# Four layers in one launch: the last layer's first bands and loads reordered, one loop written out, grouped-convolution products across images, and a projection in three rounded passes

### What is the reference?

```python
x = x + L0(_gn(x))   # 5x5 window attention, 8 heads                          (prefix a_)
x = x + L1(_gn(x))   # qkv (b_), 5x5 depthwise + 8x8 grouped conv (c_), linear attention (d_)
x = x + L2(_gn(x))   # 7x7 attention of each channel, softmax over 49 taps    (e_)
x = x + L3(_gn(x))   # 3x3 conv, weights mixed from 4 sets for each image     (f_)

# L1, linear attention and projection
kv = jnp.einsum('bgnd,bgne->bgde', k, v)
out = jnp.einsum('bgnd,bgde->bgne', q, kv)
out = out[..., :-1] / (out[..., -1:] + EPS)
return _conv2d(out, w_proj)
# L3
attn = jax.nn.softmax(logits / TEMP, axis=1)
agg_w = jnp.einsum('bko,kocij->bocij', attn, weight)
conv1(xi, wi)        # 3x3, padding 1, for each image
```

### Which lines change?

Stage a takes the statistics of a band three positions later than the add that completes it. Stage c's three runs of 7, 7 and 6 blocks (448, 448 and 384 columns) cross the images; ScalarE copies out two of them, VectorE one. Stage d lays heads out in their natural order, splits the projection's weights and inputs into rounded high and low parts (ScalarE: two copies; GpSimd: a subtraction), projects in three passes, and turns back before it projects. Stage e has its loop written out. Stage f convolves half 0 of bands 0 and 1 before half 1 of either, loads and normalises a band three ahead (was two), and VectorE adds half 0 of a band before it pairs the columns of band g+2.

```diff
 # a: vector, after add
-                if c == TILES - 1:
-                    last.then_inc(band_added, 1)
-                    dve.wait_ge(band_added, n * 2 + t // TILES + 1)
-                    for m in range(HALVES):
-                        last = nc.vector.bn_stats(st[u][:, m, :], xr[u][:, m, :])
                 last.then_inc(added, 1)
...
+                if P % BP == MEASURE_AT and (P > MEASURE_AT or not first):
+                    measure(n, (P - O_LAG - 1) // 2)
 # c
+        RUNS = ((0, 7), (7, 14), (14, 20))
+        OF_ENGINE = ((0, 2), (1,))
...
-                    for b in range(B):
+                    for r, (first, last_) in enumerate(RUNS):
                         for dx in range(K1):
                             for i, (w, x) in enumerate(((w_high, x_high), (w_high, x_low), (w_low, x_high))):
+                                blocks = x[u][:].rearrange("p b k c -> p (b k) c")
-                                                        rhs=x[u][:, b, :, dx:dx + WW],
+                                                        rhs=blocks[:, first:last_, dx:dx + WW],
 # d: gpsimd
+            def split(b, i):
+                j = b * NI + i
+                pool.wait_ge(att_copied, (j + 1) * 2)
+                if j >= 2:
+                    pool.wait_ge(projected, j - 1)
+                nc.gpsimd.tensor_tensor(att_low[j % 2][:], att[j % 2][:], att_high[j % 2][:].bitcast(F32), ALU.subtract)\
+                    .then_inc(att_split, 1)
 # d: tensor
             def project(b, i):
-                pe.wait_ge(att_copied, b * NI + i + 1)
+                pe.wait_ge(att_split, b * NI + i + 1)
                 for m in range(HALVES):
-                    last = nc.tensor.matmul(pp[:, m, :], lhsT=wp[:, st, m * PART:(m + 1) * PART],
-                                            rhs=att[i % 2][:], start=st == 0, stop=st == ST - 1)
+                    for p, (w, a) in enumerate(((wp_high, att_high), (wp_low, att_high), (wp_high, att_low))):
+                        last = nc.tensor.matmul(pp[:, m, :], lhsT=w[:, st, m * PART:(m + 1) * PART], rhs=a[i % 2][:],
+                                                start=st == 0 and p == 0, stop=st == ST - 1 and p == 2)
...
-                    if i:
-                        project(b, i - 1)
-                    elif b:
+                    if i == 0 and b:
                         project(b - 1, NI - 1)
                         ratio(b, 0)
                     back(b, i)
+                    if i:
+                        project(b, i - 1)
 # d: scalar
+                    nc.scalar.activation(att_high[i % 2][:], att_bank[:], ACT.Copy).then_inc(att_copied, 1)
                     nc.scalar.activation(att[i % 2][:], att_bank[:], ACT.Copy).then_inc(att_copied, 1)
 # e: all four engines
-            with eng.Fori(1, NB - 1) as n:
-                band(n)
+            for n in range(NB):
+                for t in range(TPB):
+                    for j in range(NTAP):
+                        step(n, t, j, first=n == 0, final=n == NB - 1)
 # f: sync
-                if g + 2 < NG:
-                    load_band(g + 2)
+                if g + 3 < NG:
+                    load_band(g + 3)
 # f: tensor
+            convolve(0, 0)
+            convolve(1, 0, between=(0, 1), after=6)
+            convolve(0, 1)
+            convolve(1, 1)
 # f: scalar
-                if g + 2 < NG:
-                    normalise(g + 2)
+                if g + 3 < NG:
+                    normalise(g + 3)
 # f: vector
+                if g == 0:
+                    add(1, 0)
+                elif g >= 2:
+                    add(g, 0)
+                if b + 1 < B and r == NBAND - 1:
+                    rest_of_w(b + 1, 0)
                 if g + 2 < NG:
                     pair_columns(g + 2)
...
-                add(g, 0)
-                if b + 1 < B and r == NBAND - 1:
-                    rest_of_w(b + 1, 0)
                 add(g, 1)
```

More of the change, by code:

```diff
@@ L278, in window_attention @@
         MASKS_AT = 2
+        MEASURE_AT = 3
         def areas(x, h):
@@ L658, in add, with measure @@
                         bias[:, 2 * HALVES + m:2 * HALVES + m + 1], res, ALU.add, ALU.add)
-                if c == TILES - 1:
-                    last.then_inc(band_added, 1)
-                    dve.wait_ge(band_added, n * 2 + t // TILES + 1)
-                    for m in range(HALVES):
-                        last = nc.vector.bn_stats(st[u][:, m, :], xr[u][:, m, :])
-                last.then_inc(added, 1)
+                last.then_inc(added, 1)
+            def measure(n, t):
+                u = place(t)[0]
+                dve.wait_ge(added, n * NT + t + 1)
+                for m in range(HALVES):
+                    last = nc.vector.bn_stats(st[u][:, m, :], xr[u][:, m, :])
+                last.then_inc(band_measured, 1)
             def step(n, P, first=False, final=False):
@@ L930, in _ @@
                     pe.wait_ge(w_low_ready, g + 1)
-                    for b in range(B):
-                        pe.wait_ge(copied[b % 2][u], n * (B // 2))
+                    for r, (first, last_) in enumerate(RUNS):
+                        k = int(r not in OF_ENGINE[0])
+                        pe.wait_ge(copied[k][u], n * len(OF_ENGINE[k]))
                         for dx in range(K1):
                             for i, (w, x) in enumerate(((w_high, x_high), (w_high, x_low), (w_low, x_high))):
-                                last = nc.tensor.matmul(pa[:, u, b, 0:NBLK * WW].rearrange("p (k c) -> p k c", c=WW),
+                                blocks = x[u][:].rearrange("p b k c -> p (b k) c")
+                                last = nc.tensor.matmul(pa[:, u, r, 0:(last_ - first) * WW].rearrange("p (k c) -> p k c", c=WW),
                                                         lhsT=w[u][:, dx].rearrange("p o y -> p (o y)"),
-                                                        rhs=x[u][:, b, :, dx:dx + WW],
+                                                        rhs=blocks[:, first:last_, dx:dx + WW],
                                                         start=dx == 0 and i == 0, stop=dx == K1 - 1 and i == 2)
@@ L957, in copy_products @@
             eng.wait_ge(stored[u], n * (STORES * 16))
-            for b in range(which, B, 2):
-                eng.wait_ge(product[u], n * B + b + 1)
-                copy(ot[u][:, b].rearrange("p k c -> p (k c)"), pa[:, u, b, 0:NBLK * WW]).then_inc(copied[which][u], 1)
+            for r in OF_ENGINE[which]:
+                first, last = RUNS[r]
+                eng.wait_ge(product[u], n * NRUN + r + 1)
+                copy(ot[u][:].rearrange("p b k c -> p (b k c)")[:, first * WW:last * WW], pa[:, u, r, 0:(last - first) * WW])\
+                    .then_inc(copied[which][u], 1)
         @block.scalar
@@ L1046, in linear_attention @@
         wp = sb("wp", [PART, ST, C])
+        wp_high = sb("wp_high", [PART, ST, C], F32R)
+        wp_low = sb("wp_low", [PART, ST, C], F32R)
         hm = sb("hm", [PART, PART])
@@ L1051, in linear_attention @@
         att = [sb(f"att{u}", [PART, PC]) for u in range(2)]
+        att_high = [sb(f"att_high{u}", [PART, PC], F32R) for u in range(2)]
+        att_low = [sb(f"att_low{u}", [PART, PC], F32R) for u in range(2)]
         xr = [sb(f"xr{u}", [PART, HALVES, PC]) for u in range(2)]
@@ L1097, in heads_of @@
             one = scales[s][b:b + 1, g:g + 1, at:at + 1]
-            return bass.AP(tensor=one.tensor, offset=one.offset, ap=[[BLKPX, G8], [3 * GPX, TG], [1, (last - first) * WW]])
+            return bass.AP(tensor=one.tensor, offset=one.offset, ap=[[3 * GPX, TG], [BLKPX, G8], [1, (last - first) * WW]])
         def pixels(run):
@@ L1150, in load, with exchange @@
                 pool.dma_start(xr[k % 2][:], of_chunk(x_in, *divmod(k, NPC))).then_inc(x_loaded[k % 2], 16)
+            def split(b, i):
[5 more added lines that the diff above has]
+                    .then_inc(att_split, 1)
+            def exchange(k):
+                pool.wait_ge(added, (k + 1) * HALVES)
+                pool.dma_start(of_chunk(x_out, *divmod(k, NPC)), xr[k % 2][:]).then_inc(stored[k % 2], 16)
             load(0)
             load(1)
+            flat = lambda t: t[:].rearrange("p s o -> p (s o)")
+            pool.wait_ge(wp_split, 1)
+            nc.gpsimd.tensor_tensor(flat(wp_low), flat(wp), flat(wp_high).bitcast(F32), ALU.subtract).then_inc(wp_split, 1)
             for k in range(B * NPC):
[L1155 to L1158, removed]
+                for i in range(ST):
+                    split(k // NPC, k % NPC * ST + i)
+                    if i == ST - 1 and k:
+                        exchange(k - 1)
+                    if i == 1 and k >= 2:
+                        load(k)
+            exchange(B * NPC - 1)
             pool.wait_ge(measured, MEASURED["d"] + B * NPC)
@@ L1269, in _ @@
                 copy_keys(j)
+                if j == QPT:
+                    act.wait_ge(wp_in, 16)
```

(76 more changed lines are left out.)

38 lines of the change are left out of this document (20 added, 18 removed).

### What did one profiled run look like?

How to read it: one execution, slowest core, us unless ns; L and a number is a source line. 1 busy time by engine, 2 the same in 40 slices (tenths; PEclk the granted TensorE clock), 3 DMA queues, 4 the chain that set the end, 5 groups by cost and what they waited for, 6 DMA issues and landing times. The chain is left out here.

```text
span 8443.0 us, 158261 instructions
## 1 busy us (share of the span) xinstructions
PE 7707.1 (91%) x56994; PEld 6686.6 (79%) x56994; DVE 5913.0 (70%) x9237; ACT 3635.7 (43%) x7024; POOL 4552.7 (54%) x1996
## 2 busy tenths in 40 slices
PE   5999998899996997999999999999999999986778
PEld 4777776699995774788888888888888888886778
DVE  5666664344442555988889889898898988975444
ACT  3555554333331332454455545555455454542221
POOL 3555551033330000777787777877778777772222
PEclk9999998999998998999999999999999999998889
DMA  3111114855554552000000000000000000004332
GB/s 138 54 65 55 65 49 164 263 140 148 144 143 191 208 187 83 13 13 18 13 13 18 13 18 13 13 18 13 18 13 14 18 14 17 12 11 150 109 110 67
DMA packets 614058, 596.62 MB, mean 71 GB/s; under 512 B 461781, under 2 KB 479317, under 8 KB 608070
## 3 DMA queue, kind: packets, MB, share of 16 engines
q1 hardware_dynamic: 579014, 483.43, 19.3%
q0 software_dynamic: 33856, 96.69, 3.1%
q10 hardware_dynamic: 576, 8.39, 0.2%
HBM read 394.64 MB, written 193.76 MB: 70 GB/s over the span
## 5 line engine op out<-in xcount | busy, mean ns | idle before, releaser
L1822 POOL TENSOR_TENSOR e_ev<-e_se,e_v 128x2048 f32<-128x2048 f32 (+1 forms) x896 | 3308.0, 3713 | 937.8 <-ACT e_se L1785 937.8
L1785 ACT ACTIVATE e_se<-e_stage 128x512 f32<-128x512 f32 x3136 | 1867.7, 597 | 2072.0 <-PE e_stage L1652 2040.1
L1913 DVE SCALAR_TENSOR_TENSOR e_stage<-e_k,e_rl,e_qp 128x512 f32<-128x512 f32 x3136 | 2294.6, 744 | 329.7 <-ACT e_se L1785 298.4
L1659 PE MATMUL e_pv_sum<-e_ident,e_ev 128*128 128x128 f32 x12544 | 1871.5, 273 | 35.1 <-issue 34.7
L1659 PE MATMUL e_pe_sum<-e_ident,e_se 128*128 128x128 f32 x12544 | 1879.3, 272 | 12.3 <-ACT e_se L1785 12.2
L1659 PEld LDWEIGHTS e_pe_sum<-e_ident,e_se 128*128 128x128 f32 x12544 | 1557.2, 140 | 241.1 <-ACT e_se L1785 16.8
L1659 PEld LDWEIGHTS e_pv_sum<-e_ident,e_ev 128*128 128x128 f32 x12544 | 1484.5, 141 | 265.2 <-issue 212.4
L1652 PE MATMUL e_stage<-e_top,e_minus 128*128 128x512 f32 x3136 | 1508.6, 481 | 50.1 <-DVE e_stage L1913 45.4
L901 POOL DMA_DIRECT2D agg<-c_ot x384 | 334.7, 874 | 888.3 <-DVE c_ot L960 777.5
L401 POOL TENSOR_TENSOR a_pr<-a_pr,a_rden 128x480 f32<-128x480 f32 x512 | 494.8, 988 | 588.1 <-DVE a_rden L634 588.1
L1652 PEld LDWEIGHTS e_stage<-e_top,e_minus 128*128 128x128 f32 x3136 | 595.6, 190 | 106.7 <-DVE e_stage L1913 80.8
(11 more groups left out here) (170 smaller groups left out, 12122.9 us busy)
## 6 DMA issues: line engine op xcount, KB each, us to landing
qkv<-b_ot SPq DMA_DIRECT2D x120, 512.0 KB, 5.9
c_xt<-qkv SPq DMA_DIRECT2D x384, 160.0 KB, 3.8
agg<-c_ot POOLq DMA_DIRECT2D x384, 160.0 KB, 2.5
f_ws<-in_L_w_sets SPq DMA_DIRECT2D x32, 1152.0 KB, 8.0
a_xb<-in_x SPq DMA_DIRECT2D x24, 768.0 KB, 5.1
a_xr<-in_x SPq DMA_DIRECT2D x32, 512.0 KB, 3.8
x<-a_xr SPq DMA_DIRECT2D x32, 512.0 KB, 2.8
b_xc<-x SPq DMA_DIRECT2D x32, 512.0 KB, 6.2
```

Source lines behind the costliest of these rows:

```text
L1659: last = nc.tensor.matmul(acc[:, c * PART:(c + 1) * PART], lhsT=src[:, c * PART:(c + 1) * PART], rhs=ident[:], is_transpose=True, start=j ...
L1785: nc.scalar.activation(se[(t * K2 + o) % NSE][:, i], stage[:, bank_of(t, j), :], ACT.Exp)\
L1822: nc.gpsimd.tensor_tensor(split(ev[(t * NG2 + g) % NEV][:, 0:size]), split(se[(t * K2 + o) % NSE][:, i:i + size]), window(v[h], h, u, o, i ...
L1913: nc.vector.scalar_tensor_tensor(rows(stage[:, bank_of(t, j), :]), win, rl[:, h, o:o + 1], rows(qp[:]), ALU.add, ALU.mult).then_inc(multip ...
```

### How fast was the old version?

| | |
|---|---|
| median of 3 runs | 8428.79 us (8426.76 to 8437.21) |
| profiled execution | 8444.72 us, span 8443.0 us, granted clock 0.97 |
| busy PE / DVE / POOL / ACT | 91% / 70% / 54% / 43% |

### What happened to the run time?

The edit saved 2.8% of the run time.

The kernel after takes 8198.37 us (median of 4 runs, 8193.89 to 8205.2) against 8433.0 before (4 runs): ratio 0.9722, 95% interval 0.9705 to 0.9739. The profiled span fell from 8443.0 to 8196.4 us, by 246.6; the medians fell by 234.6. The 12 us between them lie in the profiled execution of the kernel before, which was longer than each of its four timed runs. The stages run one after the other, so the difference can be laid out by stage.

| us | a | b | c | d | e | f |
|---|---|---|---|---|---|---|
| before | 1352.2 | 307.0 | 900.1 | 764.7 | 4271.6 | 847.4 |
| after | 1311.6 | 305.8 | 894.8 | 796.4 | 4233.5 | 654.3 |
| difference | -40.6 | -1.2 | -5.3 | +31.7 | -38.1 | -193.1 |
| predicted | -7 | 0 | -32 | +35 | -40 | -185 |

A forecast was written before the change was run, and what follows sets the result against it. The prediction's large term was f, where PE waits for VectorE's adds, held behind ScalarE's band loads. Terms -32 -40 -7 +35 -185 sum to about -229, giving 8200 us, range 8120 to 8290.

The forecast's parts named there:

- c -32: Stage c: wider matmuls, 15 triples taking 8.69 us a group instead of 9.02, about 32 us less over 96 groups.
- e -40: Stage e: PE loses some 2.7 us at each loop restart, with slower columns after; 13 to 15 seams give about 40 us.
- a -7: Stage a: later statistics let a waiting copy go first, 5 to 10 us less, entered in the sum as -7.
- d +35: Stage d: three images about even, last image +44 us, about +35 in all.
- f -185: Stage f: adds first and loads a band earlier clear PE's waits and keep the clock high; about 185 us less than 870.
- 625 us of PE time: Stage f: 4800 PE instructions at 0.130 us, the last image's rate, plus some 60 us of mixing ahead.
- The way to the other side: f stays held by weight-set loads and d's 128 steps each grow 1.4 us: about 8530 us; no separate chance given.
- the line between two stages: Stage c: matmul costs between c's 320 columns (0.150 us) and b's 512 (0.227): 448 cost 0.202, 384 cost 0.176.
- an even balance in the first three images: Stage d: rounded passes save some 0.4 us a step, but the add's 2.7 us on VectorE delay the next divide.
- +44 in the last: Stage d, last image: 1.36 us of projection move into the chain back, ratio, divide; 32 steps, +44 us.

### Why was the prediction right in its sum, and which terms were not?

The total was forecast at 8200 us and came to 8198.4. The forecast added one term for each stage: c -32, e -40, a -7, d +35, f -185. Two of the five were mis-sized and nearly cancel: a was 34 us too small a gain, c 27 too large. A third, d, has the right size by two misses that cancel. So the total within 2 us is in part luck; what was right is the large term, f, and e.

**The main cause is the last layer's loads.** Of the 246.6 us that the profiled span lost, 193.1 are in stage f (847.4 to 654.3). In the kernel before, the load of a band was issued behind the store of the last one added, came 6 us later, and VectorE stood 11.3 us in front of that band's pairing with the next add still to do; that add released the next store and the next load, a ring of 21.8 us or more a band, where PE needs 17.0. With bands loaded and scaled three ahead and nothing else changed, f took 666.5 us, 181 less, and the whole kernel 166 less. With VectorE's adds put first and nothing else changed it took 789.1, 58 less, and the whole kernel 44 less. The two measures of each gain differ because f in the kernel before took 847.4 us in one profile and 832.2 in another. The prediction named both parts and priced them together (185), so its sum held; it did not say which of them does the work, and the order of the adds gives only 11 us once the loads are early. The overlap at f's start, which the prediction gave no term, is worth 1.4 us.

Inside f's term two sizes were off and partly cancel. The forecast had 625 us of PE time, at 0.130 us for each instruction, and 60 around it. Measured were 587 us of PE time (0.118 in windows without a gap) and an estimated 93 around it, counted as the forecast did from the end of e, 25.6 us ahead of f's first load (654.3 + 25.6 - 586.9). The scaling of a band three ahead, which the change brought along, is no part of the gain: with loads three ahead and the scaling back at two, f took 628.4 us, 26 less than in the kernel after.

The granted clock is part of the main cause. In f's images before, with PE in gaps of up to 14 us, rows of 70 us show 0.84 to 0.89 of the 2.4 GHz level; with most of the gaps gone they show 1.00 in five of eight windows (7630 to 8190 us) and 0.95 in three. The same 4820 PE instructions of f kept PE busy for 633.5 us before and for 586.9 after: 46.6 of the 193.1 us came back in this way, the other 146.5 were idle time.

The way to the other side that the prediction named did not happen: f held by its weight-set loads, and 1.4 us more in each of d's 128 steps. f lost 193.1 us with those loads in place, and d grew by 31.7 us in all, 0.25 a step.

**Stage a: the term was too small (-7 for -40.6).** The row of a's key projection in the trace before names 39.9 us in which PE waited for VectorE's copy of v, which stood behind the two statistics of a band (0.685 us each, 1.37 for each of 32 bands, 44 in all). The prediction took only 5 to 10. With the bank's semaphore released early but the statistics left in their place, a stayed at 1351.8 us and the 39.9 stayed too; with the statistics moved behind, as in the kernel after, both went. So it is the place of the statistics ahead of the copy, and not the semaphore, that cost.

**Stage c: the step that failed is the line between two stages.** The prediction drew it from c's 320 columns (0.1505 us) to b's 512 (0.227), which gives 22 ns fixed and 0.40 ns a column. Within c, 320 and (on average) 427 columns take 0.1505 and 0.1989 us: 5 ns fixed and 0.455 ns a column. Fewer, wider matmuls save only the fixed part, 5 ns on 1440 matmuls, 7 us; 5.3 were measured. A second pair bears this out: with contiguous operands the two sizes take 0.1468 and 0.1939 us, again 5 ns fixed, and 0.44 ns a column. Part of c's higher price a column is therefore the operand's windows of 64 in rows of 68: with contiguous operands of the same length c took 879.7 us with four products (900.1 with windows) and 871.8 with three (894.8).

**Stage e: right.** The prediction gave 2.7 us and slower columns for each of 13 to 15 seams of the loop, 40 us; 38.1 were measured. The loop of 14 iterations has 13 gaps, where it starts anew, of 2.5 to 2.9 us each, 34.7 in all. With two bands in an iteration there were 6 gaps, 16.6 us in all, and e lost 19.5 us, about half, though the code inside still counted with the loop's register; so it is the new start of an iteration that costs.

**Stage d: right in size by luck (+31.7 for +35).** The forecast was an even balance in the first three images and +44 in the last, which makes +44 and was put down as +35. Measured: -1.8 and +53.7, and -20.2 at the front, where keys and values are loaded and where nothing was forecast. With the heads loaded in the old address order and all else in d as after, the front took 121.7 us again instead of 101.6, and d 36 us more: the natural order of heads makes those loads faster. Without it d would have lost 68 us, twice the forecast. The order on PE costs 52: with the three passes kept and the projection ahead of the turn back again, d took 744.6 us instead of 796.4. It is not the whole: 744.6 has the faster loads in it, and without their 36 us it would be about 781 (an estimate from these runs), more than the 764.7 before. In the last image only 16 of the 54 us are the order. The other 38 remain with the projection first, since there PE waits 1.55 us a step, 50.7 us in all, for two copies and a split on GpSimd, for which the prediction had no term.

### What carries over to other kernels?

When an engine waits for a load, follow the load back to what let it be issued: if that is the same engine's own last result, it is a ring. Here one more step of lead for the load was worth 181 us and a new order inside the ring 58; give the lead to the transfer alone, as an engine that works three ahead too can stand at what has not landed (26 us here). Take the price of a matmul's fixed part from two sizes in one stage, not from two stages. A serial engine's small late work (statistics) belongs behind the copy that another engine waits for, and work that covers a latency must not be moved behind it.

### What did the runs show of the hardware that was not expected?

A new start of the hardware loop left PE without instructions for about 2.7 us (13 gaps with 14 iterations, 34.7 us of issue waits; 6 gaps with 7 iterations, 16.6; none written out). The Trainium skill, Advanced Engine Details and Errata, section Control Flow Timing, puts a branch at 51 to 108 ns; the start measured here is some 25 times that, so it holds more than the branch. The trace shows what goes with it: at each of the 13 gaps, and at each of the 6, a transfer of 16 KB on a DMA queue that the profile calls instruction (q8) starts within 0.5 us of the gap's beginning and takes 0.9 to 1.5 us, with four to six of 8 KB on another such queue (q14) within a few us. With the loop written out the transfers of 16 KB are there too, 12 us or more apart in e, and PE has no such gap. This points to code that is loaded anew behind the jump; no run varied it alone.

A VectorE operation with two inputs in SBUF that starts while GpSimd subtracts ends only after GpSimd does. In the timeline of f before, the third of three operations of the same size (0.96 us for the first two):

```profile
7947.34 0.96 DVE L2341 TENSOR_TENSOR f_mw<-f_mw 128x768 f32<-128x768 f32 x1
7947.71 6.01 POOL L2153 TENSOR_TENSOR f_x_low<-f_xt,f_x_high 128x2560 fp32r<-128x2560 f32 x1 [14.99 <-ACT f_x_high L2229]
7948.33 6.21 DVE L2343 SCALAR_TENSOR_TENSOR f_mw<-f_mw 128x768 f32<-128x768 f32 x1
```

Eight operations of f before start so, and all eight end 0.8 to 2.4 us behind GpSimd's, which is about their own length. The adds, which take one operand from PSUM, keep their 0.41 us beside GpSimd's subtraction. The Trainium skill, SBUF — State Buffer, section SBUF: two separate sides, states an exclusive lock on a port pair that GpSimd shares with VectorE operations of two SBUF inputs; the trace agrees (6.21 us for 0.96).

The order in which a load's partitions follow in memory changed its speed: with the 16 heads outermost, d's front was 20 us shorter than with their 8 channels outermost, with runs of the same length. The mean busy share of the 16 DMA engines in that stretch was 1.04 and 0.54 of the profile's measure, at 253 and 206 GB/s. That looks as if the order with 8 outermost kept about half of the engines busy; which engines worked was not looked at.
